# Graph stage: the remainders of the sides and of hT on VectorE instead of GpSimd

### What does this kernel compute?

```python
def layer(h, params):                      # graph stage, run twice
    u = einsum('bid,bjd->bij', h, h) / temper
    a = softmax(u)
    delta = a * adjacency_matrix
    attn = delta / (sum(delta) + 1e-10)
    hl, hs, hr = h @ wl.T + b_l, h @ ws.T + b_s, h @ wr.T + b_r
    ctx = (attn * upper) @ hl + diag(attn) * hs + (attn * lower) @ hr
    return relu((ctx - mean) / sqrt(var + 1e-12) * g + beta)
```

### What was edited?

The remainders of hT (`left_input`) and of the sides (`left_products`) move from GpSimd's program to VectorE's, with the same waits and operands. GpSimd keeps the norm terms and the scalings (`affine`). On VectorE the new calls stand between the bias sums.

```diff
@@ VectorE
+            def left_input(l, j):
+                dve.wait_ge(hT_rounded[l].sem, hT_rounded[l].upto(j))
+                dve.wait_ge(prod_ready[l].sem, prod_ready[l].upto(j - 1))
+                dve.tensor_tensor(hT_lo[l][:, :, :], hT[l][:, :, :], hT_hi[l][:, :, :].bitcast(F32), ALU.subtract)\
+                    .then_inc(hT_left[l].sem, 1)
+
+            def left_products(l, j, first, end):
+                for n in range(first, end):
+                    t, s = n // 2, n % 2
+                    dve.wait_ge(side_rounded[l].sem, side_rounded[l].upto(j, n))
+                    dve.wait_ge(c_ready[l].sem, c_ready[l].upto(j - 1, t))
+                    dve.tensor_tensor(side_lo[l][:, t, s, :], side[l][:, t, s, :], side_hi[l][:, t, s, :].bitcast(F32),
+                                      ALU.subtract).then_inc(side_left[l].sem, 1)
...
+            left_input(0, 0)
...
                 if e is not None:
                     sum_context(1, e)
                     context_moments(1, e)
+                if f is not None:
+                    left_input(1, f)
                 if a is not None:
                     add_biases(0, a, 1, 3)
                     attention(0, a)
+                    left_products(0, a, 0, 2)
                     add_biases(0, a, 3, 6)
                 if f is not None:
                     mask_scores(1, f)
-                    add_biases(1, f, 0, 3)
+                    add_biases(1, f, 0, 2)
+                if a is not None:
+                    left_products(0, a, 2, 4)
+                if f is not None:
+                    add_biases(1, f, 2, 3)
                     attention(1, f)
+                    left_products(1, f, 0, 2)
                 if a is not None:
                     left_sides(0, a)
                 if f is not None:
                     add_biases(1, f, 3, 6)
+                if n is not None:
+                    left_input(0, n)
+                if f is not None:
+                    left_products(1, f, 2, 4)
                     left_sides(1, f)
                 if a is not None:
                     sum_context(0, a)
@@ GpSimd
             def body(i, a, f, e, n):
                 if e is not None:
                     norm_layer(1, e)
-                if f is not None:
-                    left_input(1, f)
-                if a is not None:
-                    left_products(0, a, 0, 4)
-                if e is not None:
                     affine(e)
-                if f is not None:
-                    left_products(1, f, 0, 4)
-                if n is not None:
-                    left_input(0, n)
                 if a is not None:
                     norm_layer(0, a)
```

More of the change, by code:

```diff
@@ L1294, in _ @@
             for pair in (u_masked, u_peak, u_shift, u_kept, u_sum, u_share, u_sided, sT_left,
-                         prod_biased, c_summed, c_stats, c_moments):
+                         prod_biased, hT_left, side_left, c_summed, c_stats, c_moments):
                 for s in pair:
@@ L1429, in _ @@
         def _(pool):
-            for pair in (hT_left, side_left, c_offset):
-                for s in pair:
-                    pool.sem_inc(s.sem, s.whole)
+            for s in c_offset:
+                pool.sem_inc(s.sem, s.whole)
             for s in (g_scaled, g_shifted, g_offset):
@@ L1436, in _ @@
             pool.wait_ge(consts, 3)
[L1438 to L1450, removed]
             def norm_terms(j, ready, mom, eps, rstd_, offset_, used, done):
@@ L1475, in affine @@
                                    row[:, R_LNB, None, :].broadcast_to([P, TILES, D]), ALU.add).then_inc(g_shifted.sem, 1)
-            left_input(0, 0)
             def body(i, a, f, e, n):
```

### What does the profiler show before the change?

The page is one execution under the profiler, slowest core; times in us unless marked ns, Lnnn a source line. Parts: engine busy times, 40 slices in busy tenths (PEclk is TensorE's granted clock), DMA queues, the critical chain, the costliest instruction groups (busy, mean ns, idle before and its releaser), DMA issues. The chain is left out here.

```text
span 2763.3 us, 58456 instructions
## 1 busy us (share of the span) xinstructions
PE 2515.2 (91%) x17280; PEld 2392.5 (87%) x17280; DVE 2129.5 (77%) x4290; ACT 1316.0 (48%) x3644; POOL 1478.8 (54%) x1764
## 2 busy tenths in 40 slices
PE   5999999999999999999999998699999999999996
PEld 5988888888888988888888887599999999999995
DVE  6777777777777777777777776588888888888886
ACT  4454455454455445445445444344544444444443
POOL 0454455455445445445545544366666666666665
PEclk8999999999999999999999999899999999999998
DMA  4010001001000000000100101101111111111111
GB/s 148 15 31 28 19 19 34 25 19 32 27 19 31 28 19 31 28 19 20 36 22 19 32 21 65 60 28 45 49 38 43 40 49 38 46 46 41 40 44 41
DMA packets 95043, 99.18 MB, mean 36 GB/s; under 512 B 34592, under 2 KB 91168, under 8 KB 94752
## 3 DMA queue, kind: packets, MB, share of 16 engines
q1 hardware_dynamic: 95008, 98.76, 11.7%
HBM read 70.41 MB, written 25.17 MB: 35 GB/s over the span
## 5 line engine op out<-in xcount | busy, mean ns | idle before, releaser
L889 POOL TENSOR_TENSOR h_lo<-gate,h_hi 128x256 fp32r<-128x256 f32 x384 | 309.9, 811 | 493.2 <-ACT h_hi L573 490.6
L1140 PE MATMUL g_banks<-g_w_hi,g_hT_hi 128*128 128x384 f32 x1152 | 398.2, 346 | 3.3 <-issue 3.3
L1140 PE MATMUL g_banks<-g_w_lo,g_hT_hi 128*128 128x384 f32 x1152 | 389.9, 338 | 0.0
L1140 PE MATMUL g_banks<-g_w_hi,g_hT_lo 128*128 128x384 f32 x1152 | 389.5, 338 | 0.0
L1449 POOL TENSOR_TENSOR g_side_lo<-g_side,g_side_hi 128x384 fp32r<-128x384 f32 x256 | 259.9, 1036 | 176.8 <-ACT g_side_hi L1236 176.8
L339 PE MATMUL hidden<-x1T_hi,w_hi 128*128 128x256 f32 x1152 | 336.3, 292 | 7.4 <-DVE half L740 2.1
L445 PE MATMUL y<-w_hi,h_hi 128*128 128x384 f32 x768 | 269.0, 350 | 70.4 <-POOL h_lo L889 70.2
L339 PE MATMUL hidden<-x1T_hi,w_lo 128*128 128x256 f32 x1152 | 324.4, 282 | 0.0
L339 PE MATMUL hidden<-x1T_lo,w_hi 128*128 128x256 f32 x1152 | 323.6, 281 | 0.0
L747 DVE SCALAR_TENSOR_TENSOR gate<-tanh,half 128x256 f32<-128x256 f32 x384 | 309.8, 807 | 1.4
L568 ACT ACTIVATE tanh<-half 128x256 f32<-128x256 f32 x384 | 156.9, 409 | 311.2 <-DVE half L740 311.2
(11 more groups left out here) (146 smaller groups left out, 7098.2 us busy)
## 6 DMA issues: line engine op xcount, KB each, us to landing
xT_in<-in_xT SPq DMA_DIRECT2D x32, 384.0 KB, 3.2
x_in<-in_x SPq DMA_DIRECT2D x32, 384.0 KB, 3.3
mid<-normed SPq DMA_DIRECT2D x32, 384.0 KB, 3.6
g_m_in<-mid SPq DMA_DIRECT2D x32, 384.0 KB, 3.3
g_m_res<-mid SPq DMA_DIRECT2D x32, 384.0 KB, 3.2
out<-g_result SPq DMA_DIRECT2D x32, 384.0 KB, 2.5
scratch<-in_weights SPq DMA_DIRECT2D x15, 384.0 KB, 5.9
g_near<-in_adj SPq DMA_DIRECT2D x128, 32.0 KB, 2.1
```

The costliest lines, as they stand in the source:

```text
L889: pool.tensor_tensor(h_lo[:, c % DEPTH, :], gate[:, c % 2, :], h_hi[:, c % DEPTH, :].bitcast(F32), ALU.subtract)\
L1140: mm = pe.matmul(banks[:, 3 + n % 3, 0:D], x[:, k, t * P:(t + 1) * P], w[:, r + k, :], start=(q == 0), stop=(q == len(terms) - 1))
```

### How long did it take before?

| what | value |
| --- | --- |
| median of 3 runs | 2766.75 us (2766.58 to 2770.53) |
| span of the profiled execution | 2763.3 us |
| graph stage, 2400 to 2640 us: TensorE busy | 229.36 us |
| VectorE busy | 208.98 us |
| ScalarE busy | 113.23 us |
| GpSimd busy | 158.53 us |
| granted TensorE clock there | 1.00 |
| TensorE's waits there, for VectorE's context sum (L1371) | 5.7 us in 8 waits |
| and for the sided attention (L1338) | 3.7 us in 12 waits |
| layer 1's scores started on TensorE | 2459.82 us |
| three sided products (L1338) with GpSimd idle, at 2486.80 us | 0.88 us |

### Faster or slower?

Slower: a run takes 7.9% more time than it did.

The change made the kernel slower: 2986.05 us (median of 4 runs, 2985.35 to 2986.65) against 2766.66 us for the kernel before, measured beside it; the ratio is 1.0792, 95% interval 1.0776 to 1.0807. The profiled execution of after spans 2984.5 us at a mean granted TensorE clock of 0.958, that of before 2763.3 us at 0.983.

A forecast was written before the change was run, and what follows sets the result against it. TensorE was taken to set the graph stage's pace, with VectorE's in-order program making it wait. Delays summed to 5.6 to 7 us a step, 6.4 likely, times 31 steps, about 200 us: 2965 us, range 2890 to 3025.

The forecast's parts named there:

- The late context sum: Layer 0's context sum, behind the moved hT remainder on VectorE: second contexts start later, 2.6 us a step.
- The stall for hT of layer 1, and the attention behind it: Layer 1's hT remainder before VectorE's second bias: fifth product held 2 us, next layer's first product 3 to 4.5 us late.
- GpSimd's scalings against the attention: Attention on VectorE after the second bias: predicted to run into GpSimd's two scalings, 1.85 us each, as earlier into remainders.
- VectorE's busy time: Graph stage: predicted to stay near 209 of 240 us, with 6.3 us a step of remainders added on VectorE.
- The other side: Rival: VectorE's waits all met in slack, only TensorE's 1.3 us a step go, about 2735 us; chance of faster 0.04.

### Why was the prediction right in direction and size, and where it was off?

The forecast was 2965 us with a range of 2890 to 3025, slower with 0.95; measured were 2986.05 us. It expected 6.4 us more in each of 31 steps; 219.4/31 = 7.1 us came.

**What the loss is.** VectorE's in-order program makes TensorE wait at two places. The first cause, and the main one by itself, is order: on VectorE the remainder of hT of layer 0 stands ahead of the context sum on which TensorE waits, and it cannot start until ScalarE has rounded that hT. Moved behind the sum, with the same work on every engine, the kernel took 2872.8 instead of 2986.05 us; put alone into the kernel before, it took 2882.1 instead of 2768.0 us. Either way this one instruction of 0.96 us is worth 113 to 114 us. The second cause is that layer 0's attention now runs into GpSimd's two scalings. With these cut to 8 of 384 features the kernel took 2909.0 us, 77 us less. The two do not simply add up: with both hT remainders in better places it still took 2896.4 us, and 2754.5 with the scalings cut as well, so there they are worth 142 us. The amount of work on VectorE is not the cause: in that last kernel it still made all ten remainders. A kernel with both orders mended and the whole scalings at another time was not run.

**The late context sum: right.** The sum was to come 2.6 us later than before against TensorE. The wait ahead of the second contexts grew from 0.7 to 3.2 or 3.3 us. VectorE stood 2.04 us for ScalarE's rounded hT there.

**The stall for hT of layer 1, and the attention behind it: right in kind, somewhat too large.** The second bias was to hold the fifth product by 2 us, and the next layer's first product to start 3 to 4.5 us late. TensorE waited 1.35 us at the fifth product, 1.05 for the sided attention and 0.68 for the fourth bias, 3.1 us in all, of which 0.4 had been there before: 2.7 us more, where the sum of 6.4 had counted about 3.8. One part of the difference is seen in the rows: behind the slow contexts TensorE itself came later to that place. With the context sum in time and the contexts at full clock it waited 2.67 us at the fifth product, not 1.35.

**GpSimd's scalings against the attention: right.** Two instructions of VectorE with both inputs in SBUF took 1.47 and 1.68 us during the scalings. With the scalings on 8 features the first kind averaged 284 ns instead of 590, and the kernel took 2909.0 us, 77 us less than the change. The Trainium skill, page "SBUF — State Buffer", section "SBUF: two separate sides", describes the port pair that VectorE and GpSimd share as "an **exclusive lock**, not a bandwidth split", held for a whole instruction. The trace agrees: 1.68 us for two columns during a scaling of 1.98 us, and 0.16 us without it.

**VectorE's busy time: wrong in the changed kernel.** It was to stay near 209 us in 240, and the rows show 185; but a step is longer, and VectorE was busy for 539.21/18.5 = 29.1 us in each against 610.56/23.2 = 26.3. The attention of layer 0 now meets the scalings as it used to meet the remainders, so part of the relief did not come. It came in full only with the scalings cut (612.69 us in 700, as before, with all the moved work).

**The clock: missing from the sum.** This is the term that failed. The forecast took TensorE's work as fixed at full clock. Behind each wait of 3.2 to 3.3 us the granted clock was 0.56 to 0.60 over the next 3.8 us, near the lower level (1.2 of 2.4 GHz), and the twelve matmuls of the second contexts took about 3.8 instead of 2.4 us: 1.4 us a step. In every second step it fell again, to 0.55 over 3.8 us, behind the wait of 0.68 us for the fourth bias, and eighteen matmuls took 5.0 instead of 3.4 us: 0.8 us a step in the mean. The Trainium skill, page "TensorE: Matmul & The Clock Gate", section "What's actually happening", says that the clock is set by how busy the engine has lately been, and lists two levels, idle and busy; the trace agrees, as a stretch average of 0.57 is mostly the lower one.

So the sum by measurement is 2.6 us for the context sum, 2.7 us for the three other waits and 2.2 us for the clock, 7.5 us a step. Between 2000 and 2700 us the steps took 37.5 us in the mean against 30.3, which is 7.2 us more; the 0.3 us too much are not assigned. The forecast's 6.4 came near 7.1 in part by luck: a stall that was counted too large by about 1 us stood in for half of the clock's 2.2 us.

**The other side** (VectorE freed so much that the waits fall into slack, 2735 us) did not come about. 31 steps of the 1.3 us that it names would make 2726 us. The nearest run, with the two orders mended and the scalings cut, took 2754.5 us, 0.5% under the kernel before, and it leaves out most of the scalings; that the whole work can gain is not shown.

### What carries over to other kernels?

Before work is moved to another engine, ask what the new instruction waits for, and put that time as well as its own length in front of everything behind it in the in-order program. Put alone into the kernel before, 0.96 us of work cost 3.7 us a step (114/31): its input came 2.04 us late, TensorE waited 2.96 instead of 0.72 us for what stood behind it, and its clock then fell, so that twelve matmuls took 3.8 instead of 2.4 us. Place it behind whatever the critical engine is standing for, and look for other work (here two scalings of 1.85 us) that will hold the freed instructions up in place of what was moved. Add to the sum what TensorE's clock loses behind such waits, and ask whether TensorE would have waited soon after anyway: then the slow stretch is taken from that wait, as in the kernel with one order mended, whose steps took 33.5 to 33.6 us with the low clock and without it.

### What did the runs show of the hardware that was not expected?

- The clock fell behind waits as short as these. All figures are means over 3.8 us from the end of the wait, for every step between 2000 and 2700 us. Behind waits of 3.2 to 3.3 us it was 0.56 to 0.60 in the changed kernel (19 steps) and 0.50 to 0.63 with its scalings cut (20 steps); behind 2.95 to 2.99 us, with the single instruction put into the kernel before, 0.55 to 0.57 (20 steps); behind 2.65 to 2.68 us, with that instruction moved behind the context sum, 0.50 to 0.71 in 13 steps and 1.00 in 8. In the kernel before, whose longest wait was 0.7 us, it was 1.00 throughout.
- It also fell behind a wait of 0.68 us, in every second step of the changed kernel, where waits of 1.35 and about 1.0 us had ended 7.1 and 1.3 us before it did; in the steps between, with the same three waits, it stayed at 1.00.
- Mending a second stall made the kernel slower (2896.4 against 2872.8 us). In a step at full clock TensorE had waited 4.3 us in three waits, and now waited 3.9 us in two; but the clock fell in all 21 steps instead of 13, to a mean of 0.94 instead of 0.97 over the stretch.
- GpSimd is held up by VectorE as well: of its two scalings of equal shape in the changed kernel, the second, beside which VectorE got an instruction in, took 1.98 us, and the first 1.84 us (medians of 19 each). In the kernel before both took 1.84 us.
